# A tile loop in a new order on four engines, with the memory band applied to the W2 product

## The chip, the core and the metric

One Trainium2 chip (trn2), one of its cores. The metric is device time in microseconds of one execution, lower is better. The kernel is written with hand-placed semaphores: every engine runs its instructions in the order of the program, and a wait stops all that stands behind it on that engine.

## The reference

Input `x` has 4 images of 256 channels and 32 x 32 positions, 4096 tokens in all. Three layers follow each other:

```
q, k = conv1x1(x) to 32 channels each;  v = conv1x1(x) to 256 channels
attn = softmax(q.k, over the last image axis)         # groups of 32
x    = gamma * (attn times v) + x                     # conv attention
t    = tokens of x                                    # 4 x 1024 x 256
h    = LN(t)
t    = t + h W1 + (M h) W2 + bias                     # M[n,m] = n-m for 0 < n-m <= 32, else 0
h    = LN(t)
t    = t + mixture of 32 experts (top 2 by sigmoid)   # hidden width 64
```

M is the memory band: each token takes a weighted sum of the 32 tokens before it in its image. (M h) W2 and M (h W2) are the same product.

## The kernel before

The 4096 tokens are 32 tiles of 128 (NT), 8 per image or batch (TB). A first phase projects q, k and v of batch 0. Then comes the tile loop, the part that the change touches; then the plan of the expert phase from the counts of all tiles, the expert phase over 96 expert tiles, and the output. Only the tile loop is reordered.

The loop is software-pipelined by hand. In step `s` each engine works on several tiles, each at another stage: tile `s` in softmax, `s-1` at attention times values (S_AV), `s-2` at the mix (S_MIX), `s-3` at the second norm (S_NORM2), `s-4` at routing (S_ROUTE) and `s-5` at its position in the experts' lists (S_POS). In steps 0 to 23 each step also does one of eight V projections of the next batch (`v_proj`, L944, evacuated by `v_evac`, L688), and two steps of every eight also a projection of q and k (`qk_proj`, L932; `q_evac`, `k_evac`, L678). Steps 24 to 31 have neither. In what follows a step without q and k is a plain step.

The order of the work is the order written in the four loops, engine by engine; only semaphores tie them together:

- TensorE (L999 to L1091): energies (L989), `v_proj` (L962), position counts (L1019, L1020), the mix of tile `s-2` (transposes L1033, band products L1034 and L1036), attention times values of tile `s-1` (AV, L1051: 16 matmuls of 128x256), `qk_proj` where there is one (L939), transposes for routing (L1068), twelve W products (L1078), logits (L1087).
- VectorE (L705 to L811): `t2` (L714), `gmax` (L718), `bn2` (L722), `sub` (L726), `aggr2` (L737), `ex1` (L741), `spot` (L745), `sig` (L748), `picked` (L751), `max` (L757), index (L760), `seen` (L762), `uh_lo` (L766), `gsum` (L770), `slot` (L775), `ginv` (L780), `t1` (L787, waits for AV), `hot` (L791), `bn1` (L797), `hotb` (L801), `aggr1` (L805), `v_evac` (L691), `k_evac` (L683).
- GpSimd (L484 to L517): scatter of tile `s-6` (L469, one of two rows), the three factor instructions of the second norm (L461, L463, L465), the other scatter, `t1b` (L499), `x_lo` (L476), the three factor instructions of the first norm (same lines), the multiplication of the softmax `prob` by `ginv` (L508, 128x1024), two small copies (L516, L517).
- ScalarE (L590 to L628): `uh_hi` (L595), the exponential (L599), the two normed rows (L606), `x_hi` (L577), `u2T` (L613), `ex` (L618), `u1` (L623), `q_evac`.

The mix of before works on the normed tokens: for each half of the channels it makes the transposed tile and the band product of the tile beside each other in PSUM, and both are split into a high and a low fp32r part (`uh_hi`, `uh_lo`, 512 columns). W1 then multiplies the one, W2 the other, in three terms of high and low parts, twelve matmuls of 256 columns.

`hot` compares the expert numbers in `iota_e2` with the two chosen ones, `hotb` adds its two halves, `picked` multiplies `hot` by `spot`, `seen` adds `hotb` to the running count. These four read both inputs from SBUF; `t1`, `t2`, `sub`, `uh_lo` and `v_evac` read one from PSUM.

## Time and profile before

| what | value |
|---|---|
| median of 3 runs | 580.12 us (578.53 to 583.51) |
| the profiled execution | 571.31 us |
| its span, first to last instruction | 569.5 us |
| mean granted TensorE clock | 0.914 |
| TensorE busy (matmul) | 466.8 us, 82% |
| GpSimd busy | 357.3 us, 63% |
| VectorE busy | 355.1 us, 62% |
| ScalarE busy | 206.7 us, 36% |

The shares are means over the whole span. The tile loop takes its first 340 us or so, the expert phase the rest; in the loop VectorE and GpSimd are far busier than their means say. Durations are of one profiled execution. In a timeline an instruction that follows an independent one on VectorE can start before the recorded end of the one ahead, since the two overlap in the engine's pipeline.

### The profile page before, as it was taken

The page shows a single profiled execution, that of the slowest core. Times are in us where ns is not written, and L with a number is a line of the kernel's source. Part 1 is how long each engine was busy: PE and PEld are TensorE (multiplying, and loading weights), DVE is VectorE, ACT ScalarE, POOL GpSimd, SP SyncE. Part 2 cuts the span into 40 slices and gives each one's busy share as a digit, 9 for nine tenths or more (in the row PEclk, how much of TensorE's full clock was granted, in tenths as well). Part 3 has the DMA queues.
Part 4 walks back from the last instruction along what each step waited for, and adds up shares of the span by engine and source line. Part 5 has one row for each costly group of instructions (what it writes and reads, how often), then busy time and mean ns, then how long its engine had stood idle before and what let it go on. Part 6 is the DMA issues. An engine that isn't in the chain of part 4 may idle for free.

```text
span 569.5 us, 11373 instructions
## 1 busy us (share of the span) xinstructions
PE 466.8 (82%) x3530; PEld 370.9 (65%) x3534; DVE 355.1 (62%) x969; ACT 206.7 (36%) x461; POOL 357.3 (63%) x545
## 2 busy tenths in 40 slices
PE   9899999999999999999999788859696887867000
PEld 5588878787788877777878645638575665655000
DVE  4878889999898997788988653312222222313365
ACT  3343444443444434344434313415242333331000
POOL 6555777888778888577877872655555556356100
PEclk9999999999999998999999989979797989778555
DMA  7940111311111111101111015755454434300698
GB/s 259 293 108 20 38 30 39 121 39 47 38 40 38 59 29 46 39 30 57 39 47 39 29 66 158 226 175 151 157 159 139 118 116 127 105 8 1 197 383 304
DMA packets 43684, 58.57 MB, mean 103 GB/s; under 512 B 7596, under 2 KB 37694, under 8 KB 43101
## 3 DMA queue, kind: packets, MB, share of 16 engines
q1 hardware_dynamic: 30928, 35.01, 21.6%
q0 software_dynamic: 8352, 18.72, 9.1%
q10 hardware_dynamic: 4352, 4.20, 2.1%
q8 instruction: 27, 0.44, 0.3%
q14 instruction: 25, 0.20, 0.1%
HBM read 34.87 MB, written 29.85 MB: 114 GB/s over the span
## 4 chain that ended last, share of the span: by engine, by line
PE 55%; another core or an unknown queue 10%; issue 10%; DVE 7%; POOL 6%; DMA 5%; ACT 3%; SPq 3%; POOLq 0%; ACTq 0%; DVEq 0%
PE bank L1051 18%; PE bank L1121 6%; PE bank L1129 5%; PE bank L1078 4%; PE bank L962 4%; PE E L989 3%; DMA xc_or_xin<-expert_outputs 3%; PE bank L1036 3%; PE E L1112 3%; PE bank L1033 2%; SPq L406 2%; PE bank L939 2%; PE bank L1034 2%; POOL rstd L463 1%
## 5 line engine op out<-in xcount | busy, mean ns | idle before, releaser
L546 POOL DMA_INDIRECT expert_outputs<-vT,dest x96 | 94.7, 986 | 81.1 <-ACT vT L641 53.0
L1051 PE MATMUL bank<-vT,prob 128*128 128x256 f32 x512 | 120.7, 389 | 1.5 <-POOL prob L508 1.5
L1051 PEld LDWEIGHTS bank<-vT,prob 128*128 128x128 f32 x512 | 95.8, 192 | 15.6 <-POOL prob L508 2.3
L1129 PE MATMUL bank<-values_s,k_s 64*128 x192 | 54.9, 429 | 29.7 <-issue 16.3
L469 POOL DMA_INDIRECT slot_rows<-rows,slot x64 | 69.3, 1082 | 14.8 <-POOL rows L517 8.6
L912 DVE TENSOR_SCALAR vT<-bank,wgt 128x256 f32<-128x256 f32 x48 | 21.0, 479 | 77.2 <-PE bank L1129 35.3
L1129 PEld LDWEIGHTS bank<-values_s,k_s 64*128 64x128 f32 x192 | 37.3, 206 | 40.9 <-issue 35.5
L1121 PE MATMUL bank<-prob,k_s 128*64 128x128 f32 x384 | 56.5, 308 | 8.2 <-ACT prob L634 6.8
L634 ACT ACTIVATE prob<-E 128x512 f32<-128x512 f32 x48 | 26.7, 594 | 98.3 <-remote 65.2
L508 POOL TENSOR_TENSOR prob<-prob,ginv 128x1024 f32<-128x1024 f32 x32 | 61.3, 1915 | 0.4 <-DVE ginv L780 0.4
L1121 PEld LDWEIGHTS bank<-prob,k_s 128*64 128x64 f32 x384 | 49.6, 157 | 18.3 <-issue 12.9
L899 DVE TENSOR_SCALAR k_s<-bank 64x256 f32<-64x256 f32 x48 | 19.7, 415 | 57.0 <-remote 30.9
L718 DVE TENSOR_REDUCE gmax<-E 128x32 f32<-128x1024 f32 x32 | 39.2, 1224 | 19.0 <-PE E L989 18.9
L606 ACT ACTIVATE rows<-t,rstd 128x256 f32<-128x256 f32 x64 | 35.0, 594 | 24.7 <-POOL rstd L465 24.7
L461 POOL TENSOR_SCALAR rstd<-mv 128x1 f32<-128x1 f32 x64 | 15.0, 234 | 43.9 <-DVE mv L805 25.9
L770 DVE TENSOR_REDUCE gsum<-prob 128x32 f32<-128x1024 f32 x32 | 38.8, 1212 | 1.6 <-ACT prob L599 1.6
L463 POOL TENSOR_TENSOR rstd<-rstd,half_neg 128x1 f32<-128x1 f32 x64 | 36.4, 569 | 5.3
L595 ACT ACTIVATE uh_hi<-bank 128x512 fp32r<-128x512 f32 x32 | 19.1, 597 | 56.6 <-PE bank L1036 52.3
L726 DVE TENSOR_TENSOR prob<-E,gmax 128x1024 f32<-128x1024 f32 x32 | 38.7, 1209 | 0.1
L1078 PE MATMUL bank<-w_hi,uh_hi 128*128 128x256 f32 x128 | 38.7, 302 | 0.0
L599 ACT ACTIVATE prob<-prob 128x1024 f32<-128x1024 f32 x32 | 33.7, 1053 | 11.1 <-DVE prob L726 11.1
L1078 PE MATMUL bank<-w_lo,uh_hi 128*128 128x256 f32 x128 | 36.0, 281 | 0.0
(172 smaller groups left out, 968.0 us busy)
## 6 DMA issues: line engine op xcount, KB each, us to landing
xc_or_xin<-slot_rows SPq DMA_DIRECT2D x96, 129.0 KB
xt<-x_tok SPq DMA_DIRECT2D x32, 128.0 KB, 2.2
vT<-expert_outputs SPq DMA_DIRECT2D x16, 256.0 KB, 8.9
xc_or_xin<-expert_outputs SPq DMA_DIRECT2D x16, 256.0 KB, 9.0
out<-t ACTq DMA_DIRECT2D x16, 256.0 KB, 5.9
xc_or_xin<-x_cm SPq DMA_DIRECT2D x3, 1024.0 KB, 11.6
keys_s<-keys SPq DMA_DIRECT2D x1, 2048.0 KB, 12.2
values_s<-values SPq DMA_DIRECT2D x1, 2048.0 KB, 23.9
```

What stands on the lines that cost most here:

```text
L463: g.tensor_tensor(rstd[:, t % 2, 1:2], rstd[:, t % 2, 0:1], half_neg[:, :], ALU.pow).then_inc(rstd_done, 1)
L469: g.indirect_dma_start(out=slots_d, out_offset=bass.IndirectOffsetOnAxis(ap=slot[:, t % 4, r:r + 1], axis=0), in_=rows[:, t % 4, r, :], in ...
L508: g.tensor_tensor(prob[:, t % 2], prob[:, t % 2], ginv[:, t % 2].unsqueeze(2).to_broadcast([P, WT * KB, W]), ALU.mult).then_inc(prob_done, 1)
L546: g.indirect_dma_start(out=pair_d, out_offset=bass.IndirectOffsetOnAxis(ap=dest[:, gr, k:k + 1], axis=0), in_=yb[:, gr, k, :], in_offset=None,
L606: a.activation(rows[:, t % 4, r, 0:C], t2[:, t], ACT.Identity, bias=rstd2[:, t % 2, 2:3], scale=rstd2[:, t % 2, 1:2]).then_inc(done, 1)
L718: v.tensor_reduce(gmax[:, t % 2], E[:, :].rearrange("p (a v) -> p a v", v=W), AX.X, ALU.max).then_inc(max_done, 1)
L726: v.tensor_tensor(prob[:, t % 2].rearrange("p (j w) v -> p w j v", w=WT), E[:, :].rearrange("p (w j v) -> p w j v", w=WT, v=W), gmax[:, t ...
L770: v.tensor_reduce(gsum[:, t % 2], prob[:, t % 2], AX.X, ALU.add).then_inc(sum_done, 1)
L1051: mm = m.matmul(av_p, pr[:, j, :], vT[:, b % 2, j, :], start=(j == 0), stop=(j == KB - 1))
L1078: mm = m.matmul(h_p, u[:, t % 2, a, side, :], w[:, side, a, :], start=(i == 0), stop=(i == len(terms) - 1))
L1121: mm = m.matmul(H_p[q][:, k % 2, :], kk[:, g % 2, k, a, :], uT[:, k, a, :], start=(a == 0), stop=(a == CH - 1))
L1129: mm = m.matmul(Y_p[q][:, k % 2, :], hT[:, g % 2, k, :], values_s[:, bass.ds(expert[k], 1), :], start=True, stop=True)
```

## The change

The stages become S_AV to S_POS as before and two more, S_COPY = 6 and S_SEND = 7, for the small copies and the scatters on GpSimd. The band is applied after W2: a tile is transposed, split (`uT_hi`, `uT_lo`, 256 columns) and multiplied by W1 and W2 beside each other in six matmuls of 512 columns (`hz_p`); the W2 half is split again (`z_hi` on ScalarE, `z_lo` on VectorE) and in the next step two or four fp32r band matmuls add it, with the last rows of the tile before, onto the W1 half in PSUM. `band` grows from 160 to 256 columns and gets a copy `band_r`. `rows` and `slot` get five buffers. The projection of q and k moves from steps 6 and 7 of every eight to 5 and 6. And the order of the four loops is new (tile numbers against the step `s` in brackets):

- TensorE: energies (s), `v_proj` in a plain step, transposes for routing (s-4), band products on the W2 result (s-3), transposes of `u1` (s-2), position counts (s-5), logits (s-4), AV (s-1), `qk_proj`, W products (s-2), `v_proj` in a q/k step.
- VectorE: `hotb` (s-5), `z_lo` (s-3), `gmax`, `sub` (s), `t2`, `bn2` (s-3), `uT_lo` (s-2), `aggr2` (s-3), `spot` (s-5), `ex1` (s-4), `gsum` (s), `sig` (s-4), `picked` (s-5), `t1`, `bn1`, `aggr1` (s-1), `v_evac` in a plain step or `k_evac` in a q/k step, `max` (s-4), `ginv` (s), `slot`, `seen` (s-5), index, `hot` (s-4), `v_evac` in a q/k step.
- GpSimd: `t1b` (s-2), both scatters (s-7), the two copies (s-6), factors of the second norm (s-3), `x_lo` (s+1), factors of the first norm (s-1), the multiplication (s).
- ScalarE: `u2T` (s-4), `x_hi` (s+1), `uT_hi` (s-2), `ex` (s-4), the exponential (s), `q_evac`, `z_hi` (s-2), the first normed row (s-3), the second (s-4), `u1` (s-1).

The diff, cut to its core:

```diff
-S_AV, S_MIX, S_NORM2, S_ROUTE, S_POS = 1, 2, 3, 4, 5
-LAST = S_POS
+S_AV, S_MIX, S_NORM2, S_ROUTE, S_POS, S_COPY, S_SEND = 1, 2, 3, 4, 5, 6, 7
+LAST = S_SEND
+RB = 5
+QK_STEPS = (5, 6)
...
+            for s in range(NT + LAST):
+                t = tile(s, S_MIX)
+                if t is not None:
...
+                    pool.wait_ge(t1_done, t + 1)
+                    after(pool, t2_done, t - 1)
                     g.tensor_tensor(t1b[:, t % 2], t1[:, t % 2], biasb[:, :], ALU.add).then_inc(t1b_done, 1)
+                t = tile(s, S_SEND)
+                if t is not None:
+                    pool.wait_ge(cols_done, 2 * t + 2)
+                    for r in (1, 0):
+                        scatter_rows(t, r)
...
+                t = tile(s, S_AV)
+                if t is not None:
                     layer_norm_factors(t, mv1, mv1_done, rstd1, u1_done, ve1_done, rstd1_done, nmr1_done)
-                t = s
-                if t < NT:
+                t = tile(s, 0)
+                if t is not None:
                     pool.wait_ge(inv_done, t + 1)
                     g.tensor_tensor(prob[:, t % 2], prob[:, t % 2],
...
+                t = tile(s, S_MIX)
+                if t is not None:
+                    act.wait_ge(hz_mm, t + 1)
+                    a.activation(z_hi[:, t % 2], z_p, ACT.Copy).then_inc(z_hi_done, 1)
...
+                t = tile(s, S_POS)
+                if t is not None:
+                    dve.wait_ge(hot_done, t + 1)
+                    after(dve, pos_mm, t - 1)
+                    v.tensor_tensor(hotb[:, t % 2], hot[:, t % 2, 0], hot[:, t % 2, 1], ALU.add).then_inc(hotb_done, 1)
+                t = tile(s, S_NORM2)
+                if t is not None:
+                    dve.wait_ge(z_hi_done, t + 1)
+                    v.tensor_tensor(z_lo[:, t % 2], z_p, z_hi[:, t % 2].bitcast(F32), ALU.subtract).then_inc(z_lo_done, 1)
...
+                t = tile(s, S_ROUTE)
+                if t is not None:
+                    dve.wait_ge(top_done, t + 1)
+                    v.max_index(topi[:, t % 2], top[:, t % 4], sig[:, t % 2]).then_inc(topi_done, 1)
+                    dve.wait_ge(topi_done, t + 1)
+                    v.tensor_tensor(hot[:, t % 2], iota_e2[:, :, :],
+                                    topi[:, t % 2, 0:2].unsqueeze(2).to_broadcast([P, 2, NE]),
                                     ALU.is_equal).then_inc(hot_done, 1)
...
+                t = tile(s, S_NORM2)
+                if t is not None:
+
+                    pe.wait_ge(z_lo_done, t + 1)
+                    pe.wait_ge(band_done, 1)
+                    sides = [(band_r[:, 0:P], t)] + ([(band_r[:, P:2 * P], t - 1)] if t % TB > 0 else [])
+                    terms = [(b_, z[:, n % 2, :]) for b_, n in sides for z in (z_hi, z_lo)]
+                    for i, (b_, z) in enumerate(terms):
+                        mm = m.matmul(h_p, b_, z, start=False, stop=(i == len(terms) - 1), skip_group_check=True)
+                    mm.then_inc(h_mm, 1)
...
-                    splits = [(uh_hi, w12_hi), (uh_hi, w12_lo), (uh_lo, w12_hi)]
-                    terms = [(u, w, side, a) for side in range(2) for a in range(CH) for u, w in splits]
-                    for i, (u, w, side, a) in enumerate(terms):
-                        mm = m.matmul(h_p, u[:, t % 2, a, side, :], w[:, side, a, :],
+                    terms = [(u, w, a) for a in range(CH) for u, w in ((uT_hi, w12_hi), (uT_hi, w12_lo), (uT_lo, w12_hi))]
+                    for i, (u, w, a) in enumerate(terms):
+                        mm = m.matmul(hz_p, u[:, t % 2, a, :], w[:, a].rearrange("p s n -> p (s n)"),
                                       start=(i == 0), stop=(i == len(terms) - 1))
```

## Rows read from the trace of the kernel before

**Rows 1.** The chain that ended last, in order of time: start us, us, what.

```profile
203.03 3.67 PE bank L1051 x16
...
210.89 0.33 PE bank L1033
...
212.59 3.67 PE bank L1051 x16
```

**Rows 2.** Timeline of VectorE, one plain step: start us, us, engine, line.

```profile
205.90 0.34 DVE L780 RECIPROCAL ginv<-gsum 128x32 f32<-128x32 f32 x1
206.72 0.42 DVE L787 TENSOR_TENSOR t<-bank,xt 128x256 f32<-128x256 f32 x1 [0.47 <-PE bank L1051]
207.06 1.24 DVE L791 TENSOR_TENSOR hot<-iota_e,topi 128x64 f32<-128x64 f32 x1
...
208.67 0.18 DVE L805 BATCH_NORM_AGGREGATE mv<-bn 128x2 f32<-128x6 f32 x1
208.77 0.46 DVE L691 SCALAR_TENSOR_TENSOR vT<-bank,gam,gbv 128x256 f32<-128x256 f32 x1
...
209.80 1.23 DVE L718 TENSOR_REDUCE gmax<-E 128x32 f32<-128x1024 f32 x1 [0.24 <-PE E L989]
```

**Rows 3.** Timeline of GpSimd, the same plain step.

```profile
206.77 0.74 POOL L499 TENSOR_TENSOR t1b<-t,biasb 128x256 f32<-128x256 f32 x1
207.47 0.74 POOL L476 TENSOR_TENSOR x_lo<-xc_or_xin,x_hi 128x256 fp32r<-128x256 f32 x1
208.94 0.24 POOL L461 TENSOR_SCALAR rstd<-mv 128x1 f32<-128x1 f32 x1 [0.74 <-DVE mv L805]
...
210.16 1.92 POOL L508 TENSOR_TENSOR prob<-prob,ginv 128x1024 f32<-128x1024 f32 x1
```

**Rows 4.** Windows of a q/k step, a step with lower clock, the last batch.

```profile
core 0: us, PE busy (x) PEld busy (x) DVE busy (x) ACT busy (x) POOL busy (x), PEclk, DMA share, GB/s
158.60:169.50 10.90, 10.90 (x94) 8.87 (x93) 9.80 (x27) 5.06 (x10) 7.92 (x14) 1.00 0.11 39
216.30:227.50 11.20, 10.16 (x79) 8.23 (x78) 8.80 (x23) 4.31 (x9) 9.31 (x15) 0.85 0.14 47
293.90:302.70 8.80, 8.45 (x80) 6.98 (x79) 7.55 (x23) 3.92 (x7) 7.13 (x13) 1.00 0.09 32
```

**Rows 5.** Timeline of VectorE in the drain.

```profile
332.35 0.21 DVE L775 TENSOR_REDUCE slot<-picked 128x2 int32<-128x64 f32 x1
332.48 0.22 DVE L791 TENSOR_TENSOR hot<-iota_e,topi 128x64 f32<-128x64 f32 x1
332.73 0.19 DVE L801 TENSOR_TENSOR hotb<-hot 128x32 bf16<-128x32 f32 x1
```

**Rows 6.** Timeline, the last softmax step.

```profile
314.26 1.91 POOL L508 TENSOR_TENSOR prob<-prob,ginv 128x1024 f32<-128x1024 f32 x1
...
314.64 1.61 DVE L751 TENSOR_TENSOR picked<-hot,spot 128x64 f32<-128x64 f32 x1
```

**Rows 7.** Timeline in the drain, a GpSimd instruction between two of VectorE.

```profile
327.18 0.29 DVE L791 TENSOR_TENSOR hot<-iota_e,topi 128x64 f32<-128x64 f32 x1
...
327.42 0.73 POOL L499 TENSOR_TENSOR t1b<-t,biasb 128x256 f32<-128x256 f32 x1
327.50 0.71 DVE L801 TENSOR_TENSOR hotb<-hot 128x32 bf16<-128x32 f32 x1
```

**Rows 8.** Timeline, the power instruction of the factors beside VectorE.

```profile
309.35 0.57 POOL L463 TENSOR_TENSOR rstd<-rstd,half_neg 128x1 f32<-128x1 f32 x1
309.40 0.16 DVE L762 TENSOR_TENSOR seen<-seen,hotb 128x32 bf16<-128x32 bf16 x1
```

**Rows 9.** Groups by line and shape: count, busy us, mean ns, idle before.

```profile
L683 DVE TENSOR_SCALAR k_s<-bank,bqk 32x512 f32<-32x512 f32 x14 | 10.5, 752 | 1.0 <-PE bank L939 0.6
```

**Rows 10.** Timeline of TensorE in the window with the lower clock.

```profile
220.45 0.33 PE L1033 MATMUL bank<-ident,u 128*128 128x128 f32 x1 [1.04 <-ACT u L623]
...
222.08 5.41 PE L1051 MATMUL bank<-vT,prob 128*128 128x256 f32 x16
```

More of the change, by code:

```diff
@@ L767, in _ @@
-                if soft:
+                t = tile(s, S_NORM2)
+                if t is not None:
+                    dve.wait_ge(h_mm, t + 1)
+                    dve.wait_ge(t1b_done, t + 1)
+                    v.tensor_tensor(t2[:, t], h_p, t1b[:, t % 2], ALU.add).then_inc(t2_done, 1)
+                    dve.wait_ge(t2_done, t + 1)
+                    v.bn_stats(bn2[:, t % 2], t2[:, t]).then_inc(bn2_done, 1)
+                t = tile(s, S_MIX)
+                if t is not None:
+                    dve.wait_ge(uT_hi_done, t + 1)
+                    v.tensor_tensor(uT_lo[:, t % 2], uT_p, uT_hi[:, t % 2].bitcast(F32), ALU.subtract).then_inc(uT_lo_done, 1)
@@ new lines, in _ @@
+                t = tile(s, S_NORM2)
+                if t is not None:
+                    dve.wait_ge(bn2_done, t + 1)
+                    after(dve, nmr2_done, t - 1)
+                    v.bn_aggr(mv2[:, t % 2], bn2[:, t % 2]).then_inc(mv2_done, 1)
+                t = tile(s, S_POS)
+                if t is not None:
+                    dve.wait_ge(pos_mm, t + 1)
+                    v.tensor_tensor(spot[:, t % 2], pos_p, ebase[:, :], ALU.add).then_inc(spot_done, 1)
+                t = tile(s, S_ROUTE)
@@ L769, in _ @@
+                if t is not None:
+                    dve.wait_ge(ex_done, t + 1)
+                    v.tensor_scalar(ex1[:, t % 2], ex[:, t % 2], 1.0, None, ALU.add).then_inc(ex1_done, 1)
+                t = tile(s, 0)
+                if t is not None:
                     dve.wait_ge(exp_done, t + 1)
                     v.tensor_reduce(gsum[:, t % 2], prob[:, t % 2], AX.X, ALU.add).then_inc(sum_done, 1)
-                if place:
-                    dve.wait_ge(picked_done, tp + 1)
-                    after(dve, scattered[tp % 4], 32 * (tp // 4))
-                    with nc.allow_low_precision(reason="a sum of whole numbers below 2**24, written as int32"):
-                        v.tensor_reduce(slot[:, tp % 4], picked[:, tp % 2], AX.X, ALU.add).then_inc(slot_done, 1)
@@ L776, in _ @@
-                if soft:
+                t = tile(s, S_ROUTE)
+                if t is not None:
+                    dve.wait_ge(ex1_done, t + 1)
+                    v.reciprocal(sig[:, t % 2], ex1[:, t % 2]).then_inc(sig_done, 1)
+                t = tile(s, S_POS)
+                if t is not None:
+                    dve.wait_ge(spot_done, t + 1)
+                    v.tensor_tensor(picked[:, t % 2], hot[:, t % 2],
+                                    spot[:, t % 2].unsqueeze(1).to_broadcast([P, 2, NE]), ALU.mult).then_inc(picked_done, 1)
@@ new lines, in _ @@
+                t = tile(s, S_AV)
+                if t is not None:
+                    dve.wait_ge(av_mm, t + 1)
+                    dve.wait_ge(ld_xt[t % 4], 16 * (t // 4 + 1))
+                    after(dve, t1b_done, t - 1)
+                    after(dve, u1_done, t - 1)
+                    v.tensor_tensor(t1[:, t % 2], av_p, xt[:, t % 4], ALU.add).then_inc(t1_done, 1)
+                    dve.wait_ge(t1_done, t + 1)
+                    v.bn_stats(bn1[:, t % 2], t1[:, t % 2]).then_inc(bn1_done, 1)
+                    dve.wait_ge(bn1_done, t + 1)
+                    after(dve, nmr1_done, t - 1)
+                    v.bn_aggr(mv1[:, t % 2], bn1[:, t % 2]).then_inc(mv1_done, 1)
@@ new lines, in _ @@
+                if work and not work[2]:
+                    v_evac(work[0], work[1])
+                if work:
+                    for c in work[2]:
+                        k_evac(work[0], c)
+                t = tile(s, S_ROUTE)
+                if t is not None:
+                    dve.wait_ge(sig_done, t + 1)
+                    after(dve, cols_done, 2 * (t - 3))
+                    v.max(top[:, t % 4], sig[:, t % 2]).then_inc(top_done, 1)
+                t = tile(s, 0)
+                if t is not None:
@@ L806, in _ @@
-                if work and not work[2]:
-                    v_evac(work[0], work[1])
+                t = tile(s, S_POS)
+                if t is not None:
+                    dve.wait_ge(picked_done, t + 1)
+                    after(dve, scattered[t % RB], 32 * (t // RB))
+                    with nc.allow_low_precision(reason="a sum of whole numbers below 2**24, written as int32"):
+                        v.tensor_reduce(slot[:, t % RB], picked[:, t % 2], AX.X, ALU.add).then_inc(slot_done, 1)
+                    if t < NT - 1:
+                        v.tensor_tensor(seen[:, :], seen[:, :], hotb[:, t % 2], ALU.add).then_inc(seen_done, 1)
@@ L808, in _ @@
                 if work and work[2]:
-                    for c in work[2]:
-                        k_evac(work[0], c)
                     v_evac(work[0], work[1])
@@ L997, in _ @@
             pe.wait_ge(ld_wmix, 48)
-            for s in range(NT + LAST):
+            for s in range(NT + S_POS):
                 if 0 < s < NT:
@@ L1079, in _ @@
                                       start=(i == 0), stop=(i == len(terms) - 1))
[L1080 to L1088 removed]
+                    mm.then_inc(hz_mm, 1)
```

314 lines of the change are left out of this document (125 added, 189 removed).

## The prediction

> **What bounds the kernel now.** I read the chain of waits first, then one tile step on VectorE and on GpSimd, then the same step under other loads. The tile loop runs 32 steps of one token tile each. In a plain step of the middle batches two AV groups follow each other by 212.59 - 203.03 = 9.56 us [rows 1]. The chain of such a step is: AV on TensorE (3.67), `t1`, `hot`, `bn1`, `aggr1` on VectorE, three small GpSimd instructions, `u1` on ScalarE, the band mix on TensorE (212.59 - 210.89 = 1.70) and the next AV. The reader is to see that this is a ring through all four engines and that the engine with the longest queue is close behind it: VectorE sat idle before `t1` (0.47) and before `gmax` (0.24) only [rows 2], and GpSimd for 0.74 before its first factor instruction [rows 3]. TensorE has under half a microsecond to spare in a plain step and none in a step with a q/k projection, whose window of 10.90 us is busy for 10.90 [rows 4].
>
> One number in the chain is not work. `hot` compares 64 numbers in a lane and took 1.24 us [rows 2]; in the drain, undisturbed, it takes 0.22 [rows 5]. It was issued at 207.06, while GpSimd ran `t1b` (206.77 to 207.51), and ended at 208.30, just behind the end of `x_lo` (207.47 to 208.21) [rows 2, 3]. It reads both inputs from SBUF; so do `hotb`, `seen` and `picked`. The other two cases: `picked` was issued at 314.64 under GpSimd's `prob` multiplication (314.26 to 316.17) and took 1.61 us, to 316.25 [rows 6]; `hotb` followed a `hot` during which `t1b` had started, and took 0.71 instead of 0.19 [rows 5, 7], ending 0.06 behind `t1b`. So a VectorE instruction with two SBUF inputs that comes while GpSimd runs a wide tensor-tensor waits to its end, and through the next one when two stand back to back. One issue of 1.03 us, in the middle of the ring, is the price now.
>
> **The change, part by part.** Sums are made against the profiled execution: 571.31 us, its span 569.5. The median shown is 580.12; I add the difference to that.
>
> *TensorE.* The mix of 1.70 goes; two transposes and four or two band products on the W2 result come; twelve W products of 256 columns become six of 512, the same columns. The added products cost between nothing and the 1.70 that goes, so TensorE's step is 7.9 to 9.56. I take 8.4, and nothing below hangs on it while it stays under 8.8. The order (energies, V, transposes, band, position, logits, AV, W) puts AV behind the band products, which wait for `z_lo`.
>
> *The old ring.* `hot` and `hotb` leave the stretch between `t1` and `aggr1` (1.03 + 0.2), and of the mix of 1.70 about half stays between `u1` and AV, as two transposes, the position counts and the logits (0.8 saved, an estimate; 0 to 1.7). That ring falls from 9.56 to some 7.5 and no longer decides. What is late next is VectorE's own queue, then GpSimd's.
>
> *VectorE's work.* 9.56 less 1.03, 0.47 and 0.24 is 7.8 of work in a plain step. `z_lo` and `uT_lo` have together as many columns as `uh_lo`; the extra instruction costs between 0 and a whole `t1` (0.42) and I take 0.1. The new order sets dependent instructions next to each other: `gmax`-`sub`, `t2`-`bn2`, `t1`-`bn1`, `bn1`-`aggr1`, index-`hot`, `hot`-`hotb`. An independent follower starts 0.13 after an instruction of 0.21, a dependent one 0.25 after [rows 5]: 0.12 each, six more and one fewer, 0.6. Sum 8.5.
>
> *Where the two-input instructions come to stand.* This decides. `hot` is now the last instruction of a VectorE step and `hotb` the first of the next, and GpSimd's last one is the multiplication, its next one `t1b`. Count from the start of `aggr1`. GpSimd: first factor instruction at 208.94 - 208.67 = 0.27, multiplication at 210.16 - 208.67 = 1.49 [rows 2, 3], when `ginv` is ready. VectorE, a follower starting some 0.08 before its forerunner's recorded end: `aggr1` 0.10, `v_evac` (0.46) 0.38, `max` 0.12, `ginv` (0.34) 0.27, `slot` 0.13, `seen` 0.08, the two index instructions 0.08 and 0.22 with the wait for the result, so `hot` starts at 1.38; `hotb`, dependent, 0.25 later at 1.63 [rows 2, 5]. `ginv` is done at 0.94, so the multiplication waits for its factors only. It arrives while `hot` runs, 0.14 ahead of `hotb`: the very order in which `hotb` was held at 327.50 [rows 7]. It is held until the multiplication (1.92) and `t1b` behind it (0.75) have ended, at about 1.49 + 1.87 + 0.75 = 4.1: 2.5 us lost at the head of VectorE's step. Queued behind `hotb` are `z_lo`, for which TensorE's band products, the logits and AV wait, and `gmax`.
>
> `picked` moves behind `gsum` and `sig`. From `aggr2` on VectorE runs `aggr2`, `spot`, `ex1` (0.1 each), `gsum` (as `gmax`: 1.23, the next 1.15 later) and `sig` (as `ginv`: 0.27), an estimate of 1.7 [rows 2]. GpSimd, idle when `aggr2` comes, has the three factor instructions behind it after 1.49, as with `aggr1`, and starts `x_lo` [rows 3]. `picked` lands under it, 0.2 in, and loses 0.5. Bounds: 0 and 0.74.
>
> A plain step: 8.5 + 2.5 + 0.5 = 11.5, against 9.56. This keeps itself up: with a step of 11.5 GpSimd, whose work is 9.56 - 0.74 = 8.8 at most, waits for `aggr1` in every step and starts the factors at once.
>
> By the Trainium skill (SBUF - State Buffer, "Who interferes with whom") a VectorE instruction with two SBUF inputs contends with any GpSimd instruction that reads SBUF. The trace agrees for wide ones and not for the factors: `seen` ran its usual 0.16 inside the power instruction of 0.57 [rows 8]. By the page `seen` would be held by that instruction in the new order too, and `hot` pushed behind the multiplication: some 0.4 a step, 7 us over the 19 steps below, 620 in all. I go by the rows.
>
> *A step with a projection.* VectorE has two `k_evac` of 0.75 [rows 9] ahead of `max` and `ginv`, and `v_evac` behind `hot`. The multiplication then waits for `ginv`: 0.10 + 1.5 + 0.12 + 0.34 + 0.07 = 2.13. `hot` reaches its turn at 2.5, under it, and is held to 2.13 + 1.87 + 0.75 = 4.75: 2.25 lost. 8.5 + 1.5 + 2.25 + 0.5 = 12.7 against 10.9 [rows 4].
>
> *The last batch* has no `v_evac` and no `x_lo`. `hotb` comes at 1.63 - 0.38 = 1.25 and is done before 1.49; nothing is held. The ring multiplication, AV, `t1`, `bn1`, factors, multiplication is 0.1 + 3.67 + 0.47 + 0.46 + 1.49 + 1.92 = 8.1, VectorE's work 8.5 - 0.4 = 8.1. Between 8.1 and the present 8.8 [rows 4] I take 8.4.
>
> *The rest.* Wider `band`, `band_r` and the copy of it stand in the start, beside loads: 0 to 1 us. The drain has more stations and no mix: -2 to +2. SP's queue and the expert phase issue what they did: 0. `rows` with five buffers and the scatters two steps later have a step of 11.5 to hide in.
>
> Sum: tile 0 is routed in step 4 and V projections end with step 23, so the steps held are 5 to 23, 13 plain ones and 6 with a projection (13 x 9.56 + 6 x 10.9 = 190 now): 13 x 1.94 = 25, 6 x 1.8 = 11, last eight 8 x -0.4 = -3. Together +33: 604 beside the profiled 571.3, 613 beside the median 580.1.
>
> **Rivals.**
> *1. The steps come unheld (faster).* If `hotb` is 0.2 earlier or GpSimd 0.2 later, the queues alone decide: GpSimd's 8.8 at most, VectorE's 8.5. For it: GpSimd's queue is the longer of the two, so once late it stays late, and the factors then start late. Against it: the projection steps come first (5 and 6) and leave GpSimd waiting. 13 x -0.76 - 6 x 0.5 - 3 = -16: 564.
> *2. Only the projection steps and `picked` are held (no change).* `hotb` slips in ahead of the multiplication, for instance because GpSimd needs a moment to get going after `hot`. Plain steps 8.5 + 0.5 = 9.0: 13 x -0.56 + 11 - 3 = about 0: 580.
> *3. Held, and the clock falls as well (slower still).* TensorE then idles 3 us in a step. After an idle stretch of 1.04 us in front of the transposes at 220.45 the granted clock over a window of one step was 0.85 and AV took 5.41 instead of 3.67 [rows 1, 4, 10]: 1.2 GHz for part of it, 1.7 more. AV would end some 0.65 before VectorE asks for it (`z_lo`'s end, then band, transposes, logits 1.4 and AV 3.67, against 5.8 on VectorE), so about 1.05 a step is left, 19 x 1.05 = 20: 633. Decides if it happens in most steps.
> That the W2 order itself does not pay is no rival of its own: TensorE is behind VectorE in all cases.
>
> **How the numbers follow.** Held as forecast 0.50 (613; its own range 597, with `picked` free and `t1b` not waited for in half the steps, to 630); rival 1 0.25 (564), rival 2 0.16 (580), rival 3 0.09 (633). The measurement tells about 1% from no change. Rival 1 is faster; of rival 2 0.10 is within 1%, 0.05 faster and 0.01 slower; the held cases are slower. Faster 0.30, same 0.10, slower 0.60. The range leaves out half of rival 1's lower side and rival 3's upper half: 560 to 631.
>
> **What would show it.** Right: `hotb` at 2 us and more in the plain steps of the first three batches and at 0.17 in the last; in projection steps `hot` instead; `picked` at 0.6; `gmax` starts 11.5 apart, then 8.4; TensorE idle before the band products, released by `z_lo`; `t1` to `aggr1` under 1.2. Wrong: `hotb` at 0.17 throughout, steps under 9 and GpSimd without a wait before its factors (rival 1); or long `hotb` with steps still under 9.6, which would mean that VectorE's work is under 7.

## The result and the profile after

The kernel after takes 601.05 us (595.28 to 606.04, 10 runs) beside 579.34 us (576.55 to 583.67, 10 runs) of the kernel before on the same chip: a ratio of 1.0344, 95% interval 1.0294 to 1.0394. It is slower by 21.7 us. The forecast was 613, in a range of 560 to 631. Some executions of a kernel fall into a slower state; the ratios leave these out, the medians count them.

The profiled execution of after took 608.99 us, some 8 above its median, and that of before lay some 8 below its own, so the two profiles are 37.7 us apart where the medians are 21.7. By stages (a boundary is the start of `t1` of the tile named, or of the cast that ends the loop's plan):

| stage | before | after | difference | forecast |
|---|---|---|---|---|
| start to `t1` of tile 0 | 25.14 | 26.23 | +1.1 | 0 to 1 |
| tile 0 to 4, nothing routed yet | 34.85 | 32.84 | -2.0 | 0 |
| tile 4 to 23, 13 plain steps and 6 with q and k | 189.85 | 222.35 | +32.5 | +36 |
| tile 23 to 31, the last batch | 70.54 | 65.23 | -5.3 | -3 |
| drain, to the plan | 23.06 | 21.42 | -1.6 | -2 to +2 |
| expert phase | 226.1 | 239.1 | +13.0 | 0 |

The loop is 24.7 us longer, which fits the medians. The expert phase is the same code. In the profiled runs below it took 229 to 235 us with the order of after and 225 to 231 with that of before, so most of its 13 us belongs to these two executions; whether the new order costs a few microseconds there is not shown. The whole loss stands in the third stage, and it begins there with one held instruction in each step. The timeline of VectorE of after, one plain step (start us, us, engine, line):

```profile
127.92 0.66 DVE L788 TENSOR_TENSOR picked<-hot,spot 128x64 f32<-128x64 f32 x1
...
129.40 0.18 DVE L801 BATCH_NORM_AGGREGATE mv<-bn 128x2 f32<-128x6 f32 x1
...
129.98 0.33 DVE L816 RECIPROCAL ginv<-gsum 128x32 f32<-128x32 f32 x1
...
130.31 0.16 DVE L824 TENSOR_TENSOR seen<-seen,hotb 128x32 bf16<-128x32 bf16 x1
...
130.68 0.23 DVE L830 TENSOR_TENSOR hot<-iota_e,topi 128x64 f32<-128x64 f32 x1
130.94 1.93 DVE L733 TENSOR_TENSOR hotb<-hot 128x32 bf16<-128x32 f32 x1
132.79 0.41 DVE L737 TENSOR_TENSOR z_lo<-bank,z_hi 128x256 fp32r<-128x256 f32 x1
```

The timeline of GpSimd, the same step:

```profile
127.75 0.74 POOL L488 TENSOR_TENSOR x_lo<-xc_or_xin,x_hi 128x256 fp32r<-128x256 f32 x1
129.68 0.22 POOL L473 TENSOR_SCALAR rstd<-mv 128x1 f32<-128x1 f32 x1 [1.19 <-DVE mv L801]
129.98 0.57 POOL L475 TENSOR_TENSOR rstd<-rstd,half_neg 128x1 f32<-128x1 f32 x1
130.65 0.31 POOL L477 TENSOR_SCALAR rstd<-mv,rstd 128x1 f32<-128x1 f32 x1
130.92 1.91 POOL L527 TENSOR_TENSOR prob<-prob,ginv 128x1024 f32<-128x1024 f32 x1
132.79 0.72 POOL L503 TENSOR_TENSOR t1b<-t,biasb 128x256 f32<-128x256 f32 x1
```

`hotb` adds two rows of 32 numbers. It was issued at 130.94, 0.02 behind the start of the multiplication, and ended at 132.87, 0.04 behind its end at 132.83: 1.93 us against 0.19 undisturbed [rows 5]. So it is in all 13 plain steps, and in each the multiplication is 0.01 to 0.03 ahead. `picked`, issued 0.17 behind `x_lo`, takes 0.66. GpSimd itself waited 1.19 for `aggr1` before its factors, so it is early in every step. Behind `hotb` waits `z_lo`, and for that TensorE, as its timeline shows in the same step and in the next:

```profile
133.26 0.39 PE L1056 MATMUL bank<-z_hi,band_r 128*128 128x256 f32 x1 [2.03 <-DVE z_lo L737]
...
143.61 0.58 PE L1056 MATMUL bank<-z_hi,band_r 128*128 128x256 f32 x1 [2.55 <-DVE z_lo L737]
```

An undisturbed plain step is 10.35 us from `t1` to `t1`, against 9.56 before [rows 1]. In a step with q and k, `hotb` is short and `hot` is held. The timeline of VectorE in one such step and the next:

```profile
155.39 1.72 DVE L830 TENSOR_TENSOR hot<-iota_e,topi 128x64 f32<-128x64 f32 x1
157.14 0.48 DVE L713 SCALAR_TENSOR_TENSOR vT<-bank,gam,gbv 128x256 f32<-128x256 f32 x1
157.54 0.21 DVE L733 TENSOR_TENSOR hotb<-hot 128x32 bf16<-128x32 f32 x1
...
164.87 0.42 DVE L796 TENSOR_TENSOR t<-bank,xt 128x256 f32<-128x256 f32 x1 [1.08 <-PE bank L1101]
...
166.58 1.52 DVE L705 TENSOR_SCALAR k_s<-bank,bqk 32x512 f32<-32x512 f32 x2 [0.61 <-PE bank L962]
```

And that of GpSimd in the first of the two:

```profile
155.12 1.91 POOL L527 TENSOR_TENSOR prob<-prob,ginv 128x1024 f32<-128x1024 f32 x1 [1.36 <-DVE ginv L816]
```

`hot` came 0.27 behind the multiplication's start and was held to its end. The row at 164.87 is a second loss: `t1` waited 1.08 us for AV. The windows of after, the middle of the loop and two stretches in it (columns as in [rows 4]):

```profile
60.00:268.60 208.60, 178.85 (x1344) 139.60 (x1343) 189.05 (x440) 80.86 (x173) 136.59 (x230) 0.90 0.12 39
107.00:117.00 10.00, 8.73 (x69) 7.00 (x68) 9.80 (x24) 4.07 (x9) 7.73 (x13) 0.83 0.42 144
145.00:149.00 4.00, 4.00 (x15) 3.41 (x13) 3.88 (x10) 1.52 (x3) 2.97 (x8) 0.50 0.18 66
```

The windows of the kernel before, the middle of its loop:

```profile
60.00:250.00 190.00, 186.32 (x1615) 152.00 (x1614) 169.62 (x450) 83.84 (x163) 148.76 (x246) 0.99 0.15 46
```

The granted clock is 0.90 over these steps where it was 0.99 before, 0.83 in one of the longer ones, and 0.50, the lower of its two levels (1.2 of 2.4 GHz), in a stretch that begins 1.4 us behind a wait of TensorE for `z_lo` of 2.55 us. Of the 12 plain steps before tile 22, six took 10.35 to 10.37 us and six 11.4 to 12.8.

### The profile page after: what moved, and what is told of

Same layout as the page of the kernel before. It is cut to its first block, busy times and chain, and to the rows that moved or that the text cites. A ratio compares the mean times of both kernels' runs of the same rounds, so it can differ in the third digit from the quotient of the medians.

```text
span 607.2 us, 10879 instructions
## 1 busy us (share of the span) xinstructions
PE 471.3 (78%) x3218; PEld 359.5 (59%) x3222; DVE 384.3 (63%) x1001; ACT 207.4 (34%) x494; POOL 354.7 (58%) x545
## 4 chain that ended last, share of the span: by engine, by line
PE 43%; issue 18%; DVE 15%; another core or an unknown queue 7%; POOL 6%; SPq 5%; DMA 4%; ACT 1%; DVEq 0%; POOLq 0%; ACTq 0%
PE bank L1101 15%; PE bank L1148 7%; PE bank L1156 7%; SPq L418 4%; PE E L1139 3%; PE bank L1056 2%; PE bank L1087 2%; PE bank L1113 2%; POOL slot_rows L481 2%; PE bank L962 2%; DVE gmax L741 2%; DMA xc_or_xin<-expert_outputs 1%; POOL prob L527 1%; DMA sels<-selT 1%
## 5 line engine op out<-in xcount | busy, mean ns | idle before, releaser
L1101 PE MATMUL bank<-vT,prob 128*128 128x256 f32 x512 | 132.6, 417 | 2.0 <-POOL prob L527 1.9
L1101 PEld LDWEIGHTS bank<-vT,prob 128*128 128x128 f32 x512 | 105.1, 211 | 19.1 <-POOL prob L527 2.7
L1156 PE MATMUL bank<-values_s,k_s 64*128 x192 | 58.2, 449 | 33.9 <-DVE k_s L922 29.4
L481 POOL DMA_INDIRECT slot_rows<-rows,slot x64 | 65.9, 1029 | 15.5 <-issue 15.2
L1156 PEld LDWEIGHTS bank<-values_s,k_s 64*128 64x128 f32 x192 | 39.5, 217 | 45.6 <-issue 39.6
L1148 PE MATMUL bank<-prob,k_s 128*64 128x128 f32 x384 | 59.1, 316 | 8.3 <-ACT prob L656 4.8
L633 ACT ACTIVATE z_hi<-bank 128x256 fp32r<-128x256 f32 x32 | 12.3, 384 | 98.0 <-PE bank L1113 98.0
L1056 PE MATMUL bank<-z_hi,band_r 128*128 128x256 f32 x60 | 19.7, 347 | 27.1 <-DVE z_lo L737 27.1
L1015 PE MATMUL E<-k_s,q_s 32*32 32x256 f32 x1024 | 35.0, 380 | 0.0
L1113 PE MATMUL bank<-w_hi,uT_hi 128*128 128x512 f32 x64 | 32.6, 510 | 0.0
## 6 DMA issues: line engine op xcount, KB each, us to landing
xc_or_xin<-x_cm SPq DMA_DIRECT2D x3, 1024.0 KB, 11.5
```

The source lines that it names most:

```text
L481: g.indirect_dma_start(out=slots_d, out_offset=bass.IndirectOffsetOnAxis(ap=slot[:, t % RB, r:r + 1], axis=0), in_=rows[:, t % RB, r, :], ...
L1015: mm = m.matmul(E[g * H:(g + 1) * H, cols], q_s[at, b % 2, tb, w, :], k_s[at, b % 2, g].rearrange("p j v -> p (j v)"), start=True, stop=True)
L1101: mm = m.matmul(av_p, pr[:, j, :], vT[:, b % 2, j, :], start=(j == 0), stop=(j == KB - 1))
L1113: mm = m.matmul(hz_p, u[:, t % 2, a, :], w[:, a].rearrange("p s n -> p (s n)"), start=(i == 0), stop=(i == len(terms) - 1))
L1148: mm = m.matmul(H_p[q][:, k % 2, :], kk[:, g % 2, k, a, :], uT[:, k, a, :], start=(a == 0), stop=(a == CH - 1))
L1156: mm = m.matmul(Y_p[q][:, k % 2, :], hT[:, g % 2, k, :], values_s[:, bass.ds(expert[k], 1), :], start=True, stop=True)
```

## Experiments

All ratios are to the kernel before on the same chip; a step is from `t1` to `t1` in the profiled run. The kernel after stands at 1.034.

### One SBUF input in place of two

```diff
-                    v.tensor_tensor(hotb[:, t % 2], hot[:, t % 2, 0], hot[:, t % 2, 1], ALU.add).then_inc(hotb_done, 1)
...
+                        v.tensor_reduce(hotb[:, t % 2], hot[:, t % 2].rearrange("p a e -> p e a"),
+                                        AX.X, ALU.add).then_inc(hotb_done, 1)
```

> The changed kernel with one instruction written in another way: hotb, at its place as the first instruction of a VectorE step, is a reduction over the two halves of hot (one SBUF input) in place of an addition of the halves (two SBUF inputs). Theory A (an instruction with two SBUF inputs is held by GpSimd's wide multiplication): hotb falls from 1.94 to about 0.2 us although it starts at the same moment under the same multiplication; the plain steps fall from 10.36 to about 8.6; in the q/k steps hot is still held for 1.7 and they stay above 12; 13 x -1.75 = -23, so about 578 us (570 to 586). Theory B (hotb only shows a wait for something else, such as TensorE or a semaphore, or the W2 order itself is the price): hotb stays long or the wait turns up in z_lo or gmax, steps stay above 10, 595 to 605 us.

Measured: 569.71 us (566.3 to 571.98, 10 runs), ratio 0.9911 (0.9862 to 0.9959). By their ratios the kernel after and this one are 4.3% apart, some 25 us, by the form of one instruction. The timeline of VectorE, the first plain step behind a pair with q and k (three rows), and the fifth:

```profile
88.58 0.24 DVE L832 TENSOR_TENSOR hot<-iota_e,topi 128x64 f32<-128x64 f32 x1
88.86 0.22 DVE L734 TENSOR_REDUCE hotb<-hot 128x32 bf16<-128x64 f32 x1
88.99 0.41 DVE L739 TENSOR_TENSOR z_lo<-bank,z_hi 128x256 fp32r<-128x256 f32 x1
...
123.48 0.22 DVE L734 TENSOR_REDUCE hotb<-hot 128x32 bf16<-128x64 f32 x1
```

The timeline of GpSimd, the multiplications of the same two steps:

```profile
88.83 1.91 POOL L527 TENSOR_TENSOR prob<-prob,ginv 128x1024 f32<-128x1024 f32 x1
...
124.08 1.92 POOL L527 TENSOR_TENSOR prob<-prob,ginv 128x1024 f32<-128x1024 f32 x1
```

At 88.86 `hotb` comes 0.03 behind the start of the multiplication, as in the kernel after, and takes 0.22: with one input it isn't held. That this is the number of SBUF inputs and not the kind of operation, the row behind it shows: `z_lo` is a two-input TENSOR_TENSOR as the old `hotb` was, but reads one input from PSUM, and under the same multiplication it takes its usual 0.41. But at 123.48 `hotb` comes 0.60 ahead of the multiplication, where the two-input form would not have been held either. It stood under the multiplication in three of the 13 plain steps only, each the first behind a pair with q and k. That asked a question that the forecast had left at a chance: is each step held for itself, or does one held step bring the next?

### Is each step held for itself?

Two kernels answer this. One leaves `hotb` as it is and makes GpSimd a little later in three steps:

```diff
+                    if s in (7, 15, 23):
+                        for e in range(2):
+                            g.memset(idle2[:, 4 * (s // 8) + 2 * e:4 * (s // 8) + 2 * e + 2], 0.0)
                     g.tensor_tensor(prob[:, t % 2], prob[:, t % 2],
...
```

> The kernel after, with two idle memsets of two elements a lane added on GpSimd ahead of the multiplication in steps 7, 15 and 23 alone, the first plain step behind each pair of steps with a projection. In the kernel after, the multiplication started 0.02 us ahead of hotb in all 13 plain steps; in the kernel with the one-input hotb it did so only in these three, and was 0.4 to 0.7 behind hotb in the ten others. Theory D (the hold keeps itself up: a step in which hotb slips in ahead leaves GpSimd late, and it stays late until the next projection): with the multiplication 0.1 to 0.3 later in three steps, hotb takes 0.19 to 0.22 in all plain steps, these take 8.3 to 8.9, the whole 566 to 574 us, some 30 us less for six added instructions. Rival (each step is held for itself): hotb 0.2 in the three steps, 1.94 in the ten others, 3 x 1.7 = 5 us less than the kernel after, about 595.

Measured: 569.45 us (566.58 to 575.49, 4 runs), ratio 0.9848 (0.977 to 0.9926). The timeline of GpSimd in step 7 and the one behind it:

```profile
90.07 0.22 POOL L474 TENSOR_SCALAR rstd<-mv 128x1 f32<-128x1 f32 x1 [2.72 <-DVE mv L805]
...
91.28 0.13 POOL L530 MEMSET idle<- 128x2 f32 x2
91.38 1.92 POOL L531 TENSOR_TENSOR prob<-prob,ginv 128x1024 f32<-128x1024 f32 x1
...
98.95 0.22 POOL L474 TENSOR_SCALAR rstd<-mv 128x1 f32<-128x1 f32 x1
...
100.14 1.92 POOL L531 TENSOR_TENSOR prob<-prob,ginv 128x1024 f32<-128x1024 f32 x1
```

And the `hotb` of VectorE that meets each of the two multiplications:

```profile
91.33 0.19 DVE L737 TENSOR_TENSOR hotb<-hot 128x32 bf16<-128x32 f32 x1
...
99.70 0.19 DVE L737 TENSOR_TENSOR hotb<-hot 128x32 bf16<-128x32 f32 x1
```

Two memsets put the multiplication 0.05 us behind `hotb` instead of 0.02 ahead. `hotb` is free, VectorE reaches the next `aggr1` 8.4 us later, GpSimd is still busy by then (no idle time before 98.95, 2.72 before 90.07), and the next multiplication is 0.44 behind `hotb`, later ones 0.59. In all 13 plain steps `hotb` takes 0.19, and those before tile 22 take 8.37 to 8.78.

The other uses the one-input form in steps 8, 16 and 24 alone and two inputs in the ten others:

```diff
+                    if s in (8, 16, 24):
...
+                            v.tensor_reduce(hotb[:, t % 2], hot[:, t % 2].rearrange("p a e -> p e a"),
+                                            AX.X, ALU.add).then_inc(hotb_done, 1)
+                    else:
                         v.tensor_tensor(hotb[:, t % 2], hot[:, t % 2, 0], hot[:, t % 2, 1], ALU.add).then_inc(hotb_done, 1)
```

> The kernel after, with hotb as the one-input reduction in steps 8, 16 and 24 alone (the hotb that meets the multiplications of steps 7, 15 and 23) and with two inputs in all others. Theory D: the ten other plain steps come unheld although their hotb has two inputs: 0.19 to 0.22 throughout, plain steps 8.3 to 8.9, the whole 566 to 574 us as with the one-input form everywhere. Rival (each step is held for itself): hotb 1.94 in the ten others, the whole about 595 us.

Measured: 568.21 us (567.25 to 572.39, 4 runs), ratio 0.9862 (0.9778 to 0.9946); `hotb` 0.19 in the ten steps, plain steps 8.38 to 8.91 before tile 22. Theory D holds: the loop has two steady ways to run, held at 10.35 or free at 8.78, and the first plain step behind each pair with q and k chooses. Six added instructions take some 5% off the kernel after.

### When is a held instruction let go?

The forecast had `hotb` wait for `t1b` too; it didn't. The multiplication in two halves, back to back:

```diff
-                    g.tensor_tensor(prob[:, t % 2], prob[:, t % 2],
...
+                    for h in range(2):
+                        gs = slice(h * half, (h + 1) * half)
+                        pm = g.tensor_tensor(prob[:, t % 2, gs], prob[:, t % 2, gs],
...
```

> The kernel after, with GpSimd's multiplication issued as two instructions of half the width, one right behind the other. hotb comes under the first of them. In the kernel before, hot waited through t1b and through x_lo behind it; in the kernel after, hotb was let go at the end of the multiplication although t1b followed without a gap. Theory A (a held instruction waits to the end of the one GpSimd instruction that it came under): hotb takes 0.9 to 1.1 us instead of 1.94, the undisturbed plain step about 10.35 - 0.9 = 9.4 to 9.5, the whole kernel 15 to 20 us under the kernel after. Theory B (it waits until GpSimd has a gap): hotb takes 1.9 to 2.0 as before, plain steps 10.35, the whole as the kernel after.

Measured: 567.88 us (564.08 to 570.79, 4 runs), ratio 0.9897 (0.979 to 1.0005). The timeline of VectorE, one plain step:

```profile
131.32 1.07 DVE L737 TENSOR_TENSOR hotb<-hot 128x32 bf16<-128x32 f32 x1
```

The timeline of GpSimd, the first half of the multiplication:

```profile
131.30 1.04 POOL L530 TENSOR_TENSOR prob<-prob,ginv 128x512 f32<-128x512 f32 x1
```

1.07 us in all 13 plain steps, to the end of the first half; the second stood right behind it. Theory A. `hot` in the steps with q and k took 0.85, again to the end of the first half. The plain steps fell to 8.98 to 9.00 in 12 of the 13, more than the 0.9 expected, because `picked` came free too (0.16 in 11 of the 13).

Two kernels, measured once each, bear on what remained: `hot` of the kernel before, which waited through `t1b` and `x_lo` [rows 2, 3]. The first is the kernel after with `x_lo` behind the multiplication:

```diff
-                if s + 1 < SPLITS:
-                    x_low(s + 1)
                 t = tile(s, S_AV)
...
                                     ALU.mult).then_inc(prob_done, 1)
+                if s + 1 < SPLITS:
+                    x_low(s + 1)
```

> The kernel after, with x_lo right behind the multiplication on GpSimd, so that x_lo and not t1b follows it back to back while hotb is held. What is open: in the kernel before, hot waited through t1b and the x_lo behind it; in the kernel after, hotb was let go at the multiplication's end though t1b followed. Theory A (a held instruction is let go at the end of the one it came under, whatever follows): hotb 1.94, picked 0.16, undisturbed plain steps about 10.0 as with x_lo ahead of the second-norm factors. Rival (x_lo is an instruction that takes the place of its forerunner without letting go): hotb 2.6 to 2.7, plain steps 10.7.

Measured: `hotb` 1.93 to 1.94, let go at the multiplication's end with `x_lo` behind it: theory A. The step I had wrong: 11.2 us and more in ten of the 13 plain steps, not 10.0 (the other three took 9.9), and 628.94 us in all beside 580.31. By TensorE's timeline the V product of the next step now waits for `x_lo`, before the band products, a wait that I had not counted:

```profile
107.83 0.36 PE L988 MATMUL bank<-wv_hi,x_hi 128*128 128x256 f32 x1 [2.79 <-POOL x_lo L488]
```

The second is the kernel before with `x_lo` ahead of `t1b`:

```diff
+                if s + 1 < SPLITS:
+                    x_low(s + 1)
                 t = s - S_MIX
...
-                if s + 1 < SPLITS:
-                    x_low(s + 1)
```

> The kernel before, with x_lo ahead of t1b on GpSimd, so that hot comes under x_lo and t1b follows. Theory A (hot is let go at the end of the one it came under): hot 0.5 instead of 1.24 in the plain steps. Rival 1 (any two instructions of that length back to back hold it through both): hot 1.2 as before. Rival 2 (x_lo alone takes over without letting go): hot 0.5, as in theory A, and hotb of the variant with x_lo behind the multiplication 2.6 to 2.7.

Measured: 577.44 us beside 580.31. In 6 steps `hot` came under `x_lo` and took 0.4, let go at its end though `t1b` followed, and in ten others `hotb` did; in 8 `hot` started in the same moment as `x_lo` and took 0.22. So rival 1 falls, and rival 2 by the kernel with `x_lo` behind the multiplication. In every run here an instruction held under one of GpSimd's three wide ones (the multiplication, `t1b`, `x_lo`) was let go at the end of that one, except under `t1b` with `x_lo` behind it in the kernel before, where it waited through both in all 12 cases. Why that pair differs stays open.

### The lower clock

Ten matmuls into AV's accumulator, ahead of the band products:

```diff
+                if S_POS <= s <= 23:
+                    pe.wait_ge(t1_done, s - 1)
+                    for _ in range(10):
+                        m.matmul(av_p, warm[:, 0:P], warm[:, 0:C], start=True, stop=True)
```

> The kernel after, with ten matmuls of 256 bf16 columns on TensorE ahead of the band products in steps 5 to 23, into the accumulator that AV overwrites later in the step: they fill most of the 2 us in which TensorE waits for z_lo. hotb, hot and picked are held as in the kernel after. Theory C (the plain steps of 11.4 to 12.8 us are those in which the lower clock makes AV late): the granted clock stays near 1 from step 5 to 23, all plain steps take 10.35, those with a projection 12.4, and the 19 steps fall from 222 to about 13 x 10.35 + 6 x 12.4 = 209, so 13 us less in all. Rival (the long steps have another cause, GpSimd's transfers or the projection's own wait): the steps stay as they were, 220 to 225 in all.

Measured: 592.86 us (591.07 to 594.92, 4 runs), ratio 1.0325 (1.0239 to 1.0412). The windows view, the same stretches:

```profile
60.00:268.00 208.00, 190.78 (x1578) 149.51 (x1576) 194.22 (x456) 83.15 (x178) 140.03 (x235) 0.98 0.12 40
107.00:117.00 10.00, 9.29 (x85) 7.42 (x84) 9.79 (x24) 4.20 (x9) 7.42 (x13) 1.00 0.46 146
```

The clock is 0.98 instead of 0.90, and the 12 plain steps before tile 22 all take 10.34 to 10.37: 124.2 us against 133.3. So the lower clock cost the kernel after 9 us in these steps of its profiled run. In that of the next kernel three of the 12 are lengthened and not six, so the size of this loss is not fixed. The step of tile 22, just behind the last pair with q and k, took 11.50 here instead of 9.86. The steps with q and k gained nothing (79.7 against 79.2): there the V product waits for `v_evac` behind the held `hot`, the added matmuls come behind that wait, and the band products behind both (`t2` waited 1.62 for them in one). The 19 steps fell by 7.0 us, not 13, and the whole by too little for these intervals.

### `picked` alone

`x_lo` goes ahead of the second-norm factors on GpSimd:

```diff
+                if s + 1 < SPLITS:
+                    x_low(s + 1)
                 t = tile(s, S_NORM2)
                 if t is not None:
                     layer_norm_factors(t, mv2, mv2_done, rstd2, u2_copied, ve2_done, rstd2_done, nmr2_done)
-                if s + 1 < SPLITS:
-                    x_low(s + 1)
```

> The changed kernel with x_lo ahead of the factors of the second norm on GpSimd, nothing else. Theory A: picked falls from 0.65 to 0.16 in the steps up to 23, the steps get 0.5 shorter, 19 x -0.5 = -9, about 592 us (587 to 597); hotb is still held for 1.9. Theory B (VectorE has slack there, TensorE decides): picked falls and the time stays at 601 (598 to 604).

Measured: 596.1 us (594.09 to 600.13, 4 runs), ratio 1.04 (1.0259 to 1.054). `picked` takes 0.15 to 0.17 everywhere and the undisturbed plain step 9.97 to 10.00, some 0.37 less; `hotb` stays at 1.93. The step shows the effect; the whole does not, against intervals of this width.

### The same freedom for the order of before

The kernel before, with `hot` and `hotb` moved from behind `t1` to right behind `seen`:

```diff
+                if route:
+
+                    dve.wait_ge(topi_done, tr + 1)
+                    v.tensor_tensor(hot[:, tr % 2], iota_e2[:, :, :],
...
+                    v.tensor_tensor(hotb[:, tr % 2], hot[:, tr % 2, 0], hot[:, tr % 2, 1], ALU.add).then_inc(hotb_done, 1)
```

> The kernel before with hot and hotb moved out of the ring, to just behind seen, where GpSimd scatters rows; nothing else. Theory A: hot takes 0.2 in every step and the ring loses its 1.0; TensorE's own work (some 9.2 in a plain step) then decides, the steps of the last batch fall from 8.87 to about 8.4: about -8 us against before, 571 (566 to 576). Rival: TensorE is so close that nothing is gained, 577 to 580.

Measured: 572.24 us (568.76 to 581.98, 10 runs), ratio 0.9941 (0.989 to 0.9992). `hot` takes 0.23 throughout and plain steps 8.7 to 9.3, but the last batch became uneven (8.5 to 10.2, where 8.4 was expected; the cause stays open) and the loop as a whole ended at 344.4 instead of 343.4 in the profiled runs. The hold of 1.03 us was worth little there.

### Clear of the multiplication in every step

`hotb` right behind `hot`, and `ginv`, which starts the multiplication, behind both:

```diff
-                    v.tensor_tensor(hotb[:, t % 2], hot[:, t % 2, 0], hot[:, t % 2, 1], ALU.add).then_inc(hotb_done, 1)
...
-                    v.reciprocal(ginv[:, t % 2], gsum[:, t % 2]).then_inc(inv_done, 1)
...
                                     ALU.is_equal).then_inc(hot_done, 1)
...
+                    v.tensor_tensor(hotb[:, t % 2], hot[:, t % 2, 0], hot[:, t % 2, 1], ALU.add).then_inc(hotb_done, 1)
...
+                    v.reciprocal(ginv[:, t % 2], gsum[:, t % 2]).then_inc(inv_done, 1)
```

> The changed kernel with the same instructions in another order on VectorE alone: hotb follows hot at once in the same step, and ginv, which lets GpSimd's multiplication start, comes behind both. Theory A: neither hot nor hotb is ever held (0.2 each, in the q/k steps too), the multiplication starts about 1.9 after aggr1 in place of 1.5; plain steps about 8.7, q/k steps 11 to 12; 13 x -1.65 + 6 x -1.7 = -32, so about 569 us (560 to 580). Theory B: the time moves by under 8 us, since the later multiplication delays AV by as much as the hold did.

Measured: 556.82 us (551.95 to 558.13, 4 runs), ratio 0.9671 (0.9541 to 0.9802). `hot` 0.23 and `hotb` 0.19 to 0.23 in all steps, plain steps 8.54 to 8.89, those with q and k 10.6 to 11.2. The whole lies below the 560 to 580 us expected: the 19 steps fell by 43.5 us and not by 32, since `picked` came free in most of them and the lower clock went as well. In the windows view the middle of the loop runs at full clock:

```profile
59.50:238.30 178.80, 174.24 (x1427) 134.97 (x1426) 163.06 (x470) 84.46 (x181) 143.83 (x241) 1.00 0.15 47
```

The last variant keeps `ginv` early and clears the rest, `k_evac` behind `hotb` and `x_lo` early:

```diff
+                    v.reciprocal(ginv[:, t % 2], gsum[:, t % 2]).then_inc(inv_done, 1)
                 t = tile(s, S_POS)
...
+                    v.tensor_tensor(hotb[:, t % 2], hot[:, t % 2, 0], hot[:, t % 2, 1], ALU.add).then_inc(hotb_done, 1)
+                if work:
+                    for c in work[2]:
+                        k_evac(work[0], c)
```

> The kernel after, with ginv moved up behind sig, hotb moved back to right behind hot, the two k evictions behind hotb, and on GpSimd x_lo ahead of the second-norm factors. Theory A (the holds are the whole loss; with hot and hotb both done before the multiplication, GpSimd's own queue of 8.8 us is the bound): hot 0.23, hotb 0.19, picked 0.16 everywhere, plain steps 8.6 to 8.9, those with a projection 10.2 to 10.8, the whole 548 to 557 us. Rival: with ginv early the multiplication starts 1.49 us behind aggr1, and hot or hotb comes under it again: 1.7 to 1.9 us for one of them, plain steps over 10, the whole at 590 or more.

> The kernel after with hotb right behind hot in the same step and ginv behind both, once more, beside the variant with ginv early on the same chip. Theory A: 553 to 560 us, the variant with ginv early 0 to 5 us under it, by the steps with a projection alone. Rival (GpSimd's order matters too): the variant is over 5 us faster.

Measured: 550.83 us (549.8 to 554.12, 5 runs), ratio 0.9596 (0.9519 to 0.9673), beside 557.25 us (552.58 to 559.79, 4 runs), ratio 0.9707 (0.9595 to 0.9819), of the variant ahead on the same chip. Whether GpSimd's order gives over 5 us (the rival) these ranges leave open: in the profiled runs the 19 steps are 174.9 and 178.8 us, 3.9 apart, of which the six with q and k give 2.2. The variant is the fastest kernel of this study, 4% under the one before. `picked`, expected at 0.16 everywhere, takes 0.47 to 0.60 in ten steps, and nothing waits for that. In two of the ten it came under `x_lo`. In the other eight it came at the end of a scatter, ahead of the two small copies, and ended 0.1 behind the second copy, with `x_lo` already running: it was held there without a wide instruction above it, and by what stays open. In two more steps it came 0.06 behind the start of `x_lo` and took 0.16, so who is first by a few hundredths in the records does not decide in the same way for every pair. Its timeline of VectorE in a plain step:

```profile
123.31 0.42 DVE L796 TENSOR_TENSOR t<-bank,xt 128x256 f32<-128x256 f32 x1 [0.18 <-PE bank L1099]
...
124.23 0.18 DVE L801 BATCH_NORM_AGGREGATE mv<-bn 128x2 f32<-128x6 f32 x1
...
125.56 0.19 DVE L827 TENSOR_TENSOR hotb<-hot 128x32 bf16<-128x32 f32 x1
```

Its timeline of GpSimd, the multiplication of the step before and of this one:

```profile
117.58 1.92 POOL L527 TENSOR_TENSOR prob<-prob,ginv 128x1024 f32<-128x1024 f32 x1
...
126.32 1.91 POOL L527 TENSOR_TENSOR prob<-prob,ginv 128x1024 f32<-128x1024 f32 x1
```

The multiplication comes 2.09 behind `aggr1`, 0.76 behind `hotb`, and 8.74 behind the one before it; GpSimd has no idle time in between but gaps of up to 0.3 at its scatters and factors. It is the bound, and TensorE is close behind, busy for 8.36 of the 8.74.

## Why the prediction was right

**The whole** was forecast at +33 and came at +21.7 by the medians, and at +24.7 in the loop of the two profiled runs: 3.5 less than forecast in the held stage, 2.3 in the last batch, 2.0 in the first steps and 1.6 in the drain, with 1.1 more at the start.

**The place and the mechanism** came as forecast: `hotb` held in the 13 plain steps, `hot` in the six with q and k, `picked` under `x_lo`, the last batch free, TensorE idle before the band products behind `z_lo`, `t1` to `aggr1` short (0.91). Counted from `aggr1`, `hotb` was forecast at 1.63 and came at 1.54, the multiplication at 1.49 and came at 1.52. The order held, but the 0.14 us between them was 0.02.

**Rival 1's point of decision** was put at 0.2 us and is below 0.07, as the memsets show. Its mechanism is shown: once late, GpSimd stays late, and the steps with q and k are what brings it early again. That rival would have given 564; the kernels that are free in plain steps alone took 568 to 570, and with `hot` free as well 557. With a margin of two hundredths, the chance of 0.25 for it was low.

**The price of a held plain step** was the term that was mis-sized: 11.5 forecast, 10.35 measured without the clock. `picked` lost 0.50, as forecast. `hotb` lost 1.93 - 0.19 = 1.74, not 2.5: the step that failed is "and `t1b` behind it", taken from [rows 2, 3]; the halves of the multiplication showed that `hotb` is let go at the end of the one that it came under. The remaining 10.35 - 1.74 - 0.50 = 8.1 is VectorE's bare work, forecast at 8.5.

**A step with q and k** was forecast at 12.7 and took 12.4 in the two of six in which `t1` did not wait for AV. `hot` lost 1.72 - 0.22 = 1.5 instead of 2.25, again without `t1b`; two waits came that were not in the sum: 0.61 of `k_evac` for the q and k product, and the V product's for `v_evac` behind the held `hot`.

**The clock** (rival 3) was given 20 us and a chance of its own, and came in half of the plain steps: 9 us there, as the kernel with the added matmuls shows. Behind four of the six steps with q and k `t1` waited another 1.0 to 1.6 us, 4.8 in all, for an AV of 4.5 to 5.4 instead of 3.7; no kernel here isolates that part. So +36 forecast and +32.5 measured agree in part by luck, through two errors of opposite sign: the holds are worth some 19 of the 32.5, half of what they were forecast at, and the clock, left out of the likeliest case, gives up to 14.

**The rest**: the last batch took 8.15 a step instead of 8.4; that the first steps gain, 2.0 us, was missed: they run at 8.1 to 8.4 with nothing held, as the last batch does. With the holds gone a plain step is 8.78, which is GpSimd's queue, "8.8 at most" in the forecast, and TensorE's step is no longer than that.

**The rule of the Trainium skill.** By the Trainium skill (SBUF — State Buffer, "Who interferes with whom") `seen` would have been held by the power instruction too. It took 0.16 at 130.31, inside that instruction of 129.98 to 130.55, in the new order as in the old [rows 8]; the measurement decides. The same section says that a VectorE instruction with one SBUF input, outside the two-port modes, doesn't contend with GpSimd, and the trace agrees: 0.22 for the one-input `hotb` at 88.86, under the multiplication.

## What to carry to other kernels

Before a short two-input instruction is moved on VectorE, note what GpSimd runs at that moment and who follows it on either queue: its price here was the rest of the wide GpSimd instruction that it met. Where both queues hang on the same event, a few hundredths of a microsecond can decide, and one held step can bring the next, so read the first step behind each disturbance. Put what starts the long GpSimd instruction behind the short ones, or give them one input.

## What was not expected

- Six memsets of two elements a lane on GpSimd took the kernel from a ratio of 1.034 to 0.985: a step that is 0.07 us later keeps five that follow it free.
- A held instruction didn't wait for the GpSimd instruction that stood right behind the wide one it met (1.07 us under two halves back to back), except for the one pair of the kernel before.
- With `hot` or `hotb` held on VectorE in each step TensorE's granted clock was 0.90 over 208 us, with both free (`ginv` behind them) 1.00 over 179. In the held kernel AV took 5.4 us at 101 and 159, behind waits of TensorE for `z_lo` of 1.8 and 1.6 us, but 3.7 at 134.56 behind one of 2.03: the length of the wait alone doesn't tell which step is slowed.
